# A cross-attention and expert kernel: first context chunk in parts, positions on GpSimd, last tile in halves, two reorderings

## The chip, the cores and the metric

One NeuronCore of a Trainium2 chip runs the whole program. The metric is device time in microseconds, lower is better. The engines are PE (matmul, with PEld its weight loads), DVE (vector), ACT (scalar and activation), POOL (GpSimd) and SP, which here only issues DMAs. Each engine works through its own instructions in order, and waits on semaphores for the others.

## The reference, cut to what matters

B = 8 sequences of S = 128 rows and E = 512 columns; H = 32 query heads and 8 key heads of 128; three experts, two of which are chosen per sequence. Everything is float32.

```python
def reference(x, ctx, pos, mask, g_xattn, g_ffn, Wq, Wk, Wv, Wo, gate_w, gate_b, w1, b1, w2, b2):
    x = x + tanh(g_xattn) * attention(layernorm(x), ctx, ctx, pos, mask)   # Wq, Wk, Wv, Wo
    x = x + tanh(g_ffn) * experts(layernorm(x))
    return x

def attention(query, key, value, position_ids, mask):
    q, k, v = query @ Wq, key @ Wk, value @ Wv          # 32, 8 and 8 heads of 128
    cos, sin = tables[position_ids]                      # 512 positions
    q, k = q * cos + rotate_half(q) * sin, k * cos + rotate_half(k) * sin
    scores = q @ k.T / sqrt(128), masked                 # each key head serves 4 query heads
    return softmax(scores) @ v @ Wo

def experts(h):
    # softmax over 3 gate logits (from h and the ratio of mean |h| of its rows from 38 on to that of the first 38)
    # the top two scores, normalised to sum 1, weigh the outputs of the two experts
    # that the sequence's first row ranks highest
    # expert e: f_e(h @ w1[e] + b1[e]) @ w2[e] + b2[e], with f = tanh, gelu, silu
```

## The kernel before, in words

Each float32 operand is split into a high part (rounded, by ACT) and a low part (the remainder, by DVE or POOL), and each product is three matmuls: high by high, low by high, high by low. `_hi` names the ACT copies, `_lo` the subtractions. Every engine's order is written out by hand; semaphores count finished steps.

*First stage.* The context comes as eight chunks `ctx_in[k // EC, k % EC]`, transposed on the host; a chunk is 128 partitions by 512 columns, four sequences of 128 rows. SP loads them with `c_load`, four into `rows`, and the later four into the same places once `c_lo` says that they are free. Between them it loads chunks of the weights into four places of `wraw` with `w_load`, which waits for `w_lo`; the first weight chunk is on ACT's queue. Positions follow the first chunk. PE first runs `BLANKS` matmuls on zeros, then `first_values` (L531): for each of the first four chunks c it adds to four PSUM banks, one per sequence; within chunk 0 it waits for `c_hi`, `w_hi` and `w0_half`, then `c_lo`, then `w_lo`. DVE makes the low parts of the eight context chunks and of the first eight weight chunks (L1282), and between the first and the second the four steps that turn positions into indices. POOL then gathers the rows of the rotary table with eight indirect DMAs (L1164).

*Projection tiles.* 27 tiles of keys and values (`TILE_ORDER`) follow. PE transposes the gathered tables at the first key tile: `rope_transpose(0)` and `(1)` ahead of it, `(2)` and `(3)` behind it. Transposes 2 and 3 wait for `rope_copy(0)` and `(1)` (ACT, L884), which free the two banks and which DVE's first rotation needs too. ACT walks the same tiles: from tile 2 on it copies one weight chunk per tile (`w_hi_to`, L842). Finished tiles are staged and stored to `k_scratch` and `v_scratch`; ACT's next copy into a staging place waits for that store. SP also loads x into `xacc`. At tile 19 the transposes of the normalised rows of x begin (`norm_row` on ACT, L858; `row_transpose` on PE).

*Main loop.* 64 units, a group g of four heads and a sequence b. In each one ACT copies a weight chunk (L961) and the rotated query of the unit before (L967), POOL makes their low parts (L1212, L1223). From unit 5 on PE forms score products (L647, L649) of a unit five back. For units up to `FILL` = 5 DVE adds the two halves of the rotation (L1403), later POOL does.

*Experts.* The first four items use dense results, and DVE selects between two experts' outputs (`pair_select`, L1653); `pair_transpose` on PE (L509) waits for `pair_lo_` of the item before, then `pair_hi_` (ACT, L1060) and `pair_lo_` (DVE, L1282) split it and `second_tile` multiplies it. `ranked_weights`, `weight_sums` and `slot_weights` are some twenty steps of DVE on 128 x 8 numbers that give the mixing weights, which `add_slot` needs (L1729). DVE's order there is written out: `pair_lo_(1)`, `ranked_weights`, `weight_sums`, `pair_select(4)`, `pair_lo_(2)`, `slot_weights`, `pair_lo_(3)`, `add_slot(0)`. At the end `second_tile(15)` is twelve matmuls of 512 columns into one bank, `add_slot(15)` adds them, and SP stores `out[7]` (L501).

## Time and profile before

| | |
|---|---|
| three timed runs, median | 699.56 us (699.53 to 700.69) |
| the profiled execution | 699.22 us, of which the span is 697.5 |
| PE busy | 689.6 us (99%) |
| DVE busy | 559.5 us (80%) |
| POOL, ACT busy | 400.9 us (57%), 361.2 us (52%) |
| DMA | 70.84 MB, mean 102 GB/s |

Times in the rows are microseconds from the start of the span. A row of the timeline is: start, length, engine, line, operation, what it writes and reads, shape, count, and in brackets the idle time ahead of it with what ended that. A busy PE is not a PE at its peak.

### The profile page before, as it was taken

The numbers are of one execution on the slowest core, as the hardware profiler recorded it, in microseconds if no ns is written. First come the engines' busy times: TensorE is split into PE (matmuls) and PEld (weight loads), VectorE is DVE, ScalarE is ACT, GpSimd is POOL, SyncE is SP. The second block draws the span as 40 slices with busy tenths as digits, with TensorE's granted clock in tenths as the row PEclk, the third lists the DMA queues.
The fourth block names the chain that finished last, engine by engine and source line by source line (L and its number), as shares of the span: only waits on it lengthen the run. The fifth ranks groups of instructions, "written<-read, shape, count | busy, mean of one in ns | idle before, by whom it ended". The sixth has DMA issues, their size and how long they took to land.

```text
span 697.5 us, 11568 instructions
## 1 busy us (share of the span) xinstructions
PE 689.6 (99%) x3479; PEld 578.6 (83%) x3479; DVE 559.5 (80%) x951; ACT 361.2 (52%) x961; POOL 400.9 (57%) x345
## 2 busy tenths in 40 slices
PE   9999999999999999999999999999999999999998
PEld 7788888888888888888888888888888888778886
DVE  5688787887887888888888888888888898687785
ACT  5525534545545545545545545545545578664521
POOL 5688865666666666666666666666666655240000
PEclk9999999999999999999999999999999999999999
DMA  8897564332232232222222222222232422230001
GB/s 265 309 317 310 188 220 141 107 88 63 62 92 62 60 92 62 60 85 66 60 82 70 60 82 69 60 85 66 60 80 73 123 89 77 62 91 31 1 31 60
DMA packets 65071, 70.84 MB, mean 102 GB/s; under 512 B 7680, under 2 KB 41472, under 8 KB 65024
## 3 DMA queue, kind: packets, MB, share of 16 engines
q1 hardware_dynamic: 64496, 68.98, 31.6%
q0 software_dynamic: 384, 1.05, 0.5%
q8 instruction: 19, 0.31, 0.2%
q10 hardware_dynamic: 144, 0.26, 0.1%
q14 instruction: 28, 0.23, 0.1%
HBM read 51.40 MB, written 18.87 MB: 101 GB/s over the span
## 4 chain that ended last, share of the span: by engine, by line
PE 89%; DVE 4%; ACT 3%; DMA 3%; issue 1%; POOL 0%; SPq 0%; DVEq 0%; ACTq 0%
PE q L298 30%; PE y L288 29%; PE o L665 6%; PE q L288 6%; PE s L647 5%; PE pt L509 4%; PE s L649 2%; PE o L288 2%; PE pt L288 2%; DMA wraw<-in_L_xattn_Wk 1%; PE s L509 1%; PE s L288 1%; DMA rows<-ctx_t 1%; DVE big L1282 1%; DVE split L1282 1%; ACT big L842 1%
## 5 line engine op out<-in xcount | busy, mean ns | idle before, releaser
L288 PE MATMUL y<-big,split 128*128 128x512 f32 (+1 forms) x864 | 209.3, 391 | 0.2
L288 PEld LDWEIGHTS y<-big,split 128*128 128x128 f32 x864 | 161.1, 188 | 33.8 <-DVE split L1282 0.6
L298 PE MATMUL q<-xT_hi,big 128*128 128x512 f32 x512 | 174.8, 403 | 0.0
L1220 POOL TENSOR_TENSOR roped<-rot 128x512 f32<-128x512 f32 x58 | 75.0, 1293 | 102.4 <-DVE rot L1308 102.4
L967 ACT ACTIVATE big<-roped 128x512 fp32r<-128x512 f32 x63 | 40.0, 634 | 143.4 <-POOL roped L1220 135.1
L298 PEld LDWEIGHTS q<-xT_hi,big 128*128 128x128 f32 x512 | 96.2, 188 | 19.1
L981 ACT ACTIVATE prob<-scores,nmax 128x128 f32<-128x128 f32 x256 | 99.8, 391 | 20.6 <-DVE nmax L1440 20.5
L1234 POOL TENSOR_TENSOR prob<-prob,prec 128x512 f32<-128x512 f32 x64 | 66.6, 1040 | 61.3 <-DVE prec L1445 61.3
L298 PE MATMUL q<-xT_lo,big 128*128 128x512 f32 x256 | 99.6, 389 | 0.0
L1223 POOL TENSOR_TENSOR big<-roped,big 128x512 fp32r<-128x512 f32 x63 | 81.5, 1294 | 10.7 <-ACT big L967 10.7
L1212 POOL TENSOR_TENSOR big<-wraw,big 128x512 fp32r<-128x512 f32 x64 | 83.0, 1298 | 0.0
L1445 DVE RECIPROCAL prec<-psums 128x4 f32<-128x4 f32 x64 | 11.4, 178 | 66.0 <-ACT prob L981 65.8
L647 PE MATMUL s<-kv,big 128*128 128x256 f32 x256 | 62.5, 322 | 0.4 <-POOL big L1223 0.4
L950 ACT ACTIVATE split<-o 128x512 fp32r<-128x512 f32 x57 | 34.0, 597 | 55.2 <-PE o L665 55.1
L649 PE MATMUL s<-kv,big 128*128 128x128 f32 x256 | 57.0, 223 | 0.0
L1170 POOL TENSOR_TENSOR big<-wraw,big 128x512 fp32r<-128x512 f32 x32 | 41.0, 1291 | 27.3 <-ACT big L842 27.3
L1304 DVE TENSOR_TENSOR rot<-q,rope 128x512 f32<-128x512 f32 x72 | 49.1, 682 | 8.2 <-PE q L298 5.2
L298 PEld LDWEIGHTS q<-xT_lo,big 128*128 128x128 f32 x256 | 48.4, 189 | 8.7
L665 PE MATMUL o<-split,kv 128*128 128x512 f32 x192 | 54.3, 391 | 0.0
L1449 DVE SCALAR_TENSOR_TENSOR xacc<-y,gates,xacc 128x512 f32<-128x512 f32 x64 | 47.9, 748 | 4.6 <-PE y L288 0.7
L647 PEld LDWEIGHTS s<-kv,big 128*128 128x128 f32 x256 | 48.2, 188 | 3.3 <-POOL big L1223 0.8
L649 PEld LDWEIGHTS s<-kv,big 128*128 128x128 f32 x256 | 48.8, 191 | 2.5
(200 smaller groups left out, 1275.0 us busy)
## 6 DMA issues: line engine op xcount, KB each, us to landing
wraw<-in_L_xattn_Wq SPq DMA_DIRECT2D x32, 256.0 KB, 3.1
wraw<-in_L_xattn_Wo SPq DMA_DIRECT2D x32, 256.0 KB, 2.9
kv<-k_scratch SPq DMA_DIRECT2D x64, 128.0 KB, 2.5
kv<-v_scratch SPq DMA_DIRECT2D x64, 128.0 KB, 2.7
v_scratch<-split SPq DMA_DIRECT2D x12, 512.0 KB, 4.0
wraw<-in_L_ffn_w SPq DMA_DIRECT2D x24, 256.0 KB, 2.9
k_scratch<-split SPq DMA_DIRECT2D x10, 512.0 KB, 3.5
k_scratch<-kv SPq DMA_DIRECT2D x6, 512.0 KB, 3.5
```

The costliest lines, as they stand in the source:

```text
L288: mm = pe.matmul(bank_[:, :], stationary(s, c), moving(m, c), start=(c == 0 and n == 0), stop=(c == EC - 1 and n == 2))
L298: mm = pe.matmul(bank_[:, :].rearrange("p (b t) -> p b t", b=BH), weights[s][:, c, h * P:(h + 1) * P], source[m][:, half * BH:(half + 1) * ...
L647: pe.matmul(sbanks[:, 2 * h * P:(2 * h + 2) * P], q[0], kv[:, bs % NKV, 0:2, :].rearrange("p m k -> p (m k)"), start=True, stop=False)
L649: mm = pe.matmul(sbanks[:, 2 * h * P:(2 * h + 1) * P], q[1], kv[:, bs % NKV, 0, :], start=False, stop=True)
L665: mm = pe.matmul(obank[:, :], kv[:, bs % NKV, 2 + s, :], split[:, 1, m, :], start=(n == 0), stop=(n == 2))
L981: a = act.activation(prob[:, 0, h * P:(h + 1) * P], scores[:, h * P:(h + 1) * P], ACT.Exp, bias=nmax[:, turn, h:h + 1], accum_out=psums[:, ...
L1212: pool.tensor_tensor(buf[1][:, b % EC, :], wraw[:, b % NW, :], buf[0][:, b % EC, :].bitcast(F32), ALU.subtract).then_inc(w_lo, 1)
L1220: pool.tensor_tensor(roped[:, :], rot[:, 0, :], rot[:, 1, :], ALU.add).then_inc(q_roped, 1)
L1223: pool.tensor_tensor(q_split(1, bq // BH, bq % HG), roped[:, :], q_split(0, bq // BH, bq % HG).bitcast(F32), ALU.subtract).then_inc(q_lo, 1)
L1234: pool.tensor_tensor(heads(prob[:, 1, :]), heads(prob[:, 0, :]), prec[:, turn, :].unsqueeze(2).to_broadcast([P, HG, P]), ALU.mult).then_in ...
L1304: dve.tensor_tensor(to[:, 0, :], bank_[:, :], table(0, 0, D), ALU.mult)
L1449: dve.scalar_tensor_tensor(out=xacc[:, b3, :], in0=ybank[b3 % 2][:, :], scalar=gates[:, 0:1], in1=xacc[:, b3, :], op0=ALU.mult, op1=ALU.ad ...
```

## The change

- `BLANKS` is 7 instead of 9. Context chunk 0 comes in two DMAs of 256 columns, and ACT copies it in two halves, `c0_half` and `c_hi`. DVE alone copies the first weight chunk, and splits it ahead of the context chunk. PE's order in chunk 0 becomes: high parts of sequences 0 and 1, high by low of the same, then 2 and 3, then the low context parts.
- Chunks 4 to 7 are loaded into `xacc[:, 0:4]` instead of behind the first four. The loads of x into these places wait for the matching `c_lo`.
- The positions' DMA and the four index steps move to POOL, the DMA behind its first memset.
- `rope_copy(0)` and `(1)` move from ACT's tile 4 to tile 2, ahead of the weight chunk copied there.
- In units up to `FILL` ACT copies the query ahead of the weight chunk.
- `pair_select(4)` and `pair_lo_(2)` move ahead of `ranked_weights` and `weight_sums`.
- The last second tile is computed, added and stored in two halves of 256 columns, the first store on ACT's queue.

```diff
-BLANKS = 9
+BLANKS = 7
@@ sync
             def c_load(k):
-                if k >= NROW:
-                    sp.wait_ge(c_lo, k - NROW + 1)
-                sp.dma_start(rows[:, k % NROW, :], ctx_in[k // EC, k % EC]).then_inc(c_in[k % NROW], 16)
-
-            for k in range(EC):
+                sp.dma_start(staged(k), ctx_in[k // EC, k % EC].rearrange("p (b t) -> p b t", b=BH)
+                             ).then_inc(c_in[k], 16)
+
+            sp.dma_start(rows[:, 0, 0:2 * P], ctx_in[0, 0][:, 0:2 * P]).then_inc(c0_in, 16)
+            sp.dma_start(rows[:, 0, 2 * P:4 * P], ctx_in[0, 0][:, 2 * P:4 * P]).then_inc(c_in[0], 16)
+            for k in range(1, EC):
                 c_load(k)
-                if k >= 1:
-                    w_load(k, w_chunks[k]).then_inc(w_in[k % NW], 16)
-                else:
-                    sp.dma_start(posi[:, :], pos).then_inc(pos_in, 16)
+                w_load(k, w_chunks[k]).then_inc(w_in[k % NW], 16)
...
                 if m < B:
+                    if m < PIECES - NROW:
+                        sp.wait_ge(c_lo, NROW + m + 1)
                     sp.dma_start(xacc[:, m, :], x[m]).then_inc(x_in[m], 16)
...
-            for b in range(B):
+            for b in range(B - 1):
...
-            sp.wait_ge(out_done, 16 * B)
+            sp.wait_ge(f_acc, 2 * B)
+            sp.dma_start(out[B - 1][:, 256:512], xacc[:, B - 1, 256:512]).then_inc(out_done, 16)
+            sp.wait_ge(out_done, 16 * (B + 1))
@@ tensor, first_values
-                    pe.wait_ge(c_hi, c + 1)
                     pe.wait_ge(w_hi, c + 1)
                     if c == 0:
-                        pe.wait_ge(w0_half, 1)
+                        pe.wait_ge(c0_half, 1)
+                        part(c, 0, 0, 0)
+                        part(c, 1, 0, 0)
+                        pe.wait_ge(w_lo, c + 1)
+                        part(c, 0, 0, 1)
+                        part(c, 1, 0, 1)
+                        pe.wait_ge(c_hi, c + 1)
+                        part(c, 2, 0, 0)
+                        part(c, 3, 0, 0)
+                        part(c, 2, 0, 1)
+                        part(c, 3, 0, 1)
+                        pe.wait_ge(c_lo, c + 1)
+                        for b in range(BH):
+                            part(c, b, 1, 0)
+                        continue
+                    pe.wait_ge(c_hi, c + 1)
...
+            def last_second_tile(n):
+                j = 2 * B - 1
+                pe.wait_ge(pair_lo, j + 1)
+                for hf in range(2):
+                    pe.wait_ge(f_acc, j - 3 + hf)
+                    to = (obank, ybank[0])[hf]
+                    for c in range(EC):
+                        w = [big[:, bass.ds(n, 1), m, c * 512 + hf * 256:c * 512 + (hf + 1) * 256].rearrange(
+                            "p n k -> p (n k)") for m in range(2)]
+                        for k, (a, m) in enumerate(PASSES):
+                            mm = pe.matmul(to[:, 0:256], pair_at(j)[:, a, c * P:(c + 1) * P], w[m],
+                                           start=(c == 0 and k == 0), stop=(c == EC - 1 and k == 2))
+                    mm.then_inc((last_mm, f2)[hf], 1)
@@ scalar
-            c_hi_(0)
-            act.wait_ge(w_in[0], 16)
-            act.activation(w_target(0)[0][0][:, 0, 0:256], wraw[:, 0, 0:256], ACT.Copy).then_inc(w0_half, 1)
+            act.wait_ge(c0_in, 16)
+            act.activation(piece(0, 0)[:, 0:2, :], staged(0)[:, 0:2, :], ACT.Copy).then_inc(c0_half, 1)
+            act.wait_ge(c_in[0], 16)
+            act.activation(piece(0, 0)[:, 2:4, :], staged(0)[:, 2:4, :], ACT.Copy).then_inc(c_hi, 1)
...
-                if m == BH:
+                if m == 2:
                     rope_copy(0)
                     rope_copy(1)
...
+                if past > FILL:
+                    weight_hi()
                 if has(1):
                     ...
                     act.activation(q_split(0, bq // BH, bq % HG), roped[:, :], ACT.Copy).then_inc(q_hi, 1)
+                if past <= FILL:
+                    weight_hi()
...
+            act.wait_ge(last_acc, 1)
+            act.dma_start(out[B - 1][:, 0:256], xacc[:, B - 1, 0:256]).then_inc(out_done, 16)
@@ gpsimd (the four steps are those taken from vector)
             pool.memset(xT[0][:, 0, :, :].bitcast(F32), 0.0).then_inc(blank_ok, 1)
+            pool.dma_start(posi[:, :], pos).then_inc(pos_in, 16)
...
+            pool.wait_ge(pos_in, 16)
+            pool.tensor_copy(posf[:, 0, :], posi[:, :]).then_inc(pos_step, 1)
...
@@ vector
-            dve.tensor_copy(w_target(0)[0][0][:, 0, 256:512], wraw[:, 0, 256:512]).then_inc(w_hi, 1)
+            dve.tensor_copy(w_target(0)[0][0][:, 0, :], wraw[:, 0, :]).then_inc(w_hi, 1)
+            w_lo_(0)
+            dve.wait_ge(c0_half, 1)
             c_lo_(0)
...
+            pair_select(4)
+            pair_lo_(2)
             ranked_weights()
             weight_sums()
-            pair_select(4)
-            pair_lo_(2)
...
-            add_slot(2 * B - 1)
+            for hf in range(2):
+                dve.wait_ge((last_mm, f2)[hf], (1, 2 * B)[hf])
+                dve.wait_ge(f_bias, B * NX)
+                at = slice(hf * 256, (hf + 1) * 256)
+                dve.scalar_tensor_tensor(out=xacc[:, B - 1, at], in0=(obank, ybank[0])[hf][:, 0:256],
+                                         scalar=weight[:, 0, B - 1:B], in1=xacc[:, B - 1, at],
+                                         op0=ALU.mult, op1=ALU.add).then_inc((last_acc, f_acc)[hf], 1)
```

## Rows read from the trace of the kernel before

**Rows 1.** The page's busy line: time, share of the span, instructions of each engine.
```profile
PE 689.6 (99%) x3479; PEld 578.6 (83%) x3479; DVE 559.5 (80%) x951; ACT 361.2 (52%) x961; POOL 400.9 (57%) x345
```

**Rows 2.** Timeline of the start (columns as told above).
```profile
1.39 4.21 PE L562 MATMUL o<-xT_hi 128*128 128x512 f32 x9 [1.39 <-POOL xT_hi L1144]
...
4.30 0.63 ACT L868 ACTIVATE big<-rows 128x512 fp32r<-128x512 f32 x1 [1.77 <-DMA rows<-ctx_t]
4.50 0.29 DVE L1318 CAST big<-wraw 128x256 fp32r<-128x256 f32 x1 [4.50 <-DMA wraw<-in_L_xattn_Wv]
...
5.39 1.07 PE L531 MATMUL y<-big 128*128 128x512 f32 x2
...
5.68 5.51 SPq L410 DMA_DIRECT2D rows<-ctx_t  x4
...
7.23 0.62 PE L531 MATMUL s<-big 128*128 128x512 f32 x2
...
7.69 0.62 PE L531 MATMUL y<-big 128*128 128x512 f32 x2
```

**Rows 3.** Timeline of the rope tables; then POOL's gathers, by their line.
```profile
23.68 0.58 ACT L884 ACTIVATE rope<-pt 128x512 f32<-128x512 f32 x1
...
24.41 0.63 PE L509 MATMUL pt<-ident,prob 128*128 128x128 f32 x4 [0.91 <-ACT rope L884]
...
L1164 POOL DMA_INDIRECT rot<-rope_rows,posi x4: 946/982/1194, 7.2 to 11.3; - x4
...
DMA to landing us min/median/max: 4.0/4.5/6.4
```

**Rows 4.** Timeline around the first normalised rows of x.
```profile
54.73 0.63 ACT L877 ACTIVATE kv<-roped 128x512 fp32r<-128x512 f32 x1 [2.90 <-DMA k_scratch<-kv]
...
62.21 1.52 ACT L858 ACTIVATE rows<-xacc,nmr,rstd 128x512 f32<-128x512 f32 x2 [0.58 <-DVE nmr L1368]
...
63.60 0.60 PE L509 MATMUL pt<-ident,rows 128*128 128x128 f32 x4
```

**Rows 5.** Timelines of DVE, ACT and PE around the first score product.
```profile
103.24 1.21 DVE L1403 TENSOR_TENSOR roped<-rot 128x512 f32<-128x512 f32 x1
...
106.22 0.63 ACT L961 ACTIVATE big<-wraw 128x512 fp32r<-128x512 f32 x1 [2.54 <-DMA wraw<-in_L_xattn_Wq]
...
108.79 0.38 PE L647 MATMUL s<-kv,big 128*128 128x256 f32 x1 [0.36 <-POOL big L1223]
...
109.07 0.33 PE L647 MATMUL s<-kv,big 128*128 128x256 f32 x1
...
109.30 0.34 PE L647 MATMUL s<-kv,big 128*128 128x256 f32 x1
```

**Rows 6.** Timelines of POOL, DVE, ACT and PE around the ranking.
```profile
617.14 2.55 POOL L1170 TENSOR_TENSOR big<-wraw,big 128x512 fp32r<-128x512 f32 x2 [1.22 <-ACT big L842]
...
618.19 2.17 DVE L1564 TENSOR_TENSOR scores<-scores 128x8 f32<-128x8 f32 x8
...
620.44 0.58 ACT L1060 ACTIVATE split<-s 128x512 fp32r<-128x512 f32 x1
...
621.58 0.68 DVE L1282 TENSOR_TENSOR split<-s,split 128x512 fp32r<-128x512 f32 x1
...
622.40 0.63 PE L509 MATMUL s<-ident,prob 128*128 128x128 f32 x4 [0.60 <-DVE split L1282]
622.42 0.89 DVE L1564 TENSOR_TENSOR scores<-scores 128x8 f32<-128x8 f32 x7
...
625.63 0.60 PE L509 MATMUL s<-ident,rows 128*128 128x128 f32 x4
```

**Rows 7.** Timeline of the end; then its window (time, engines' busy, clock, DMA share).
```profile
691.28 2.88 PE L288 MATMUL o<-big,split 128*128 x12
...
694.27 0.75 DVE L1729 SCALAR_TENSOR_TENSOR xacc<-o,scores,xacc 128x512 f32<-128x512 f32 x1 [1.97 <-PE o L288]
...
694.00:697.50 3.50, 0.16 (x1) 0.00 (x0) 0.75 (x1) 0.00 (x0) 0.00 (x0) 1.00 0.20 75
```

More of the change, by code:

```diff
@@ L155, in bank_user @@
             return n - 4 if n < 3 * BH + 2 else n - 2
-        c_in = [sem(f"c_in{k}") for k in range(NROW)]
+        c_in = [sem(f"c_in{k}") for k in range(PIECES)]
         c_hi, c_lo = sem("c_hi"), sem("c_lo")
+        c0_in, c0_half = sem("c0_in"), sem("c0_half")
         x_in = [sem(f"x_in{b}") for b in range(B)]
@@ L165, in build @@
         w_in = [sem(f"w_in{k}") for k in range(NW)]
-        w_hi, w_lo, w0_half = sem("w_hi"), sem("w_lo"), sem("w0_half")
+        w_hi, w_lo = sem("w_hi"), sem("w_lo")
         pool_const, ident_ok, blank_ok = sem("pool_const"), sem("ident_ok"), sem("blank_ok")
@@ L200, in build @@
         b1_in, b2_in = sem("b1_in"), sem("b2_in")
+        last_mm, last_acc = sem("last_mm"), sem("last_acc")
         f_z, f_fn, f_sel, f_t = sem("f_z"), sem("f_fn"), sem("f_sel"), sem("f_t")
@@ L273, in staged @@
         def staged(k):
-            return rows[:, k % NROW, :].rearrange("p (b t) -> p b t", b=BH)
+            return (rows[:, k, :] if k < NROW else xacc[:, k - NROW, :]).rearrange("p (b t) -> p b t", b=BH)
         def heads(ap):
@@ L833, in _ @@
             second_tile(2 * B - 2, n)
-            second_tile(2 * B - 1, second_pick(2 * B - 1))
+            last_second_tile(second_pick(2 * B - 1))
         @block.scalar
@@ L866, in c_hi_ @@
             def c_hi_(k):
-                act.wait_ge(c_in[k % NROW], 16 * (k // NROW + 1))
+                act.wait_ge(c_in[k], 16)
                 act.activation(piece(0, k), staged(k), ACT.Copy).then_inc(c_hi, 1)
@@ L958, in unit, with weight_hi @@
                         act.wait_ge(k_proj, 2 * B)
-                buf = wb[par] if b < EC else wa[1 - par]
-                act.wait_ge(w_in[b % NW], (g * 2 + ((W_A + b) // NW + 1)) * 16)
-                act.activation(buf[0][:, b % EC, :], wraw[:, b % NW, :], ACT.Copy).then_inc(w_hi, 1)
+                def weight_hi():
+                    buf = wb[par] if b < EC else wa[1 - par]
+                    act.wait_ge(w_in[b % NW], (g * 2 + ((W_A + b) // NW + 1)) * 16)
+                    act.activation(buf[0][:, b % EC, :], wraw[:, b % NW, :], ACT.Copy).then_inc(w_hi, 1)
+                if past > FILL:
+                    weight_hi()
                 if has(1):
@@ L1159, in _ @@
                                pattern=[[0, P]], channel_multiplier=-1).then_inc(pool_const, 1)
+            pool.wait_ge(pos_in, 16)
+            pool.tensor_copy(posf[:, 0, :], posi[:, :]).then_inc(pos_step, 1)
+            pool.wait_ge(pos_step, 1)
+            pool.tensor_scalar(posf[:, 1, :], posf[:, 0, :], 0.0, float(MAX_POS), ALU.is_lt, ALU.mult
+                              ).then_inc(pos_step, 1)
+            pool.wait_ge(pos_step, 2)
+            pool.tensor_tensor(posf[:, 2, :], posf[:, 0, :], posf[:, 1, :], ALU.add).then_inc(pos_step, 1)
+            pool.wait_ge(pos_step, 3)
+            pool.tensor_scalar(posi[:, :], posf[:, 2, :], 0.0, float(MAX_POS - 1), ALU.max, ALU.min
+                              ).then_inc(pos_ok, 1)
             pool.wait_ge(pos_ok, 1)
@@ L1317, in _ @@
             dve.wait_ge(w_in[0], 16)
-            dve.tensor_copy(w_target(0)[0][0][:, 0, 256:512], wraw[:, 0, 256:512]).then_inc(w_hi, 1)
+            dve.tensor_copy(w_target(0)[0][0][:, 0, :], wraw[:, 0, :]).then_inc(w_hi, 1)
+            w_lo_(0)
+            dve.wait_ge(c0_half, 1)
             c_lo_(0)
-            dve.wait_ge(w0_half, 1)
-            w_lo_(0)
-            dve.wait_ge(pos_in, 16)
-            dve.tensor_copy(posf[:, 0, :], posi[:, :]).then_inc(pos_step, 1)
-            dve.wait_ge(pos_step, 1)
-            dve.tensor_scalar(posf[:, 1, :], posf[:, 0, :], 0.0, float(MAX_POS), ALU.is_lt, ALU.mult
-                              ).then_inc(pos_step, 1)
-            dve.wait_ge(pos_step, 2)
-            dve.tensor_tensor(posf[:, 2, :], posf[:, 0, :], posf[:, 1, :], ALU.add).then_inc(pos_step, 1)
-            dve.wait_ge(pos_step, 3)
-            dve.tensor_scalar(posi[:, :], posf[:, 2, :], 0.0, float(MAX_POS - 1), ALU.max, ALU.min
-                              ).then_inc(pos_ok, 1)
-            for k in range(1, EC):
+            c_lo_(1)
+            w_lo_(1)
+            for k in range(2, EC):
                 c_lo_(k)
```

## The prediction, made before the changed kernel ran

> **What bounds the kernel now.** I read four views, in this order. The page's busy line comes first: PE is busy for 99% of the span, DVE for 80%, nothing else is near [rows 1]. Next comes the list of what PE waited for: next to nothing. Beside the wait ahead of its first instruction and one at the end of the main loop, which the change does not touch, it names three short stalls, and the change touches all three [rows 3, 5, 6]. So almost nothing can be won or lost except where PE starts, where it stops, and at these three. Then I read the timelines around the five places, and last the work after PE's last matmul.
>
> A reading rule for the rows: matmuls are pipelined. A pair of 512 columns shows 0.62, but the next pair starts 0.46 later [rows 2], so one step is 0.23 and a row overhangs by about 0.16. An idle time measured from a row's end is short by that much: the stalls of 0.91, 0.36 and 0.60 are really 1.07, 0.52 and 0.76 us.
>
> The profiled execution took 699.22 us, 1.7 more than its span; the three timed runs have a median of 699.56. The sum is made against 699.22.
>
> **Part by part.**
>
> *Start.* Nine blank matmuls run from 1.39 and the first real one starts at 5.39, directly behind them [rows 2]: 0.44 each, half the later rate, so the clock was at the lower of its two levels. The first context chunk lands at 4.30, the first weights at 4.50 [rows 2]. Seven blanks end 0.88 earlier, at 4.51. Then PE waits for the copy of half a chunk (ACT; between half and all of its 0.63, I take 0.40) and for the whole first weight copy, now all DVE's: 0.29 for half of it [rows 2], so up to 0.58. From 4.30 to 4.50 that gives 4.8 to 5.1, and PE at 4.9 to 5.2. PE gains 0.2 to 0.5 us of start, but at half rate: 0.1 to 0.25 of work, and about 0.1 because its first pair no longer takes 1.07. I take 0.25; bounds 0 and 0.5. The low part of the weights comes a split (0.68, [rows 6]) after the copy, at 5.8 at most; two matmuls at the lower rate cover that. The later chunks keep their places in SP's queue, since the second half takes the slot of the positions. Chunks 4 to 7 go to xacc without waiting; the x rows that now wait for c_lo are issued after all eight chunks are done. If they were not, each would stop everything behind it on SP.
>
> *Positions on POOL.* Four DVE instructions leave; DVE only waited there, so nothing is gained. On POOL the DMA and the four steps stand ahead of eight gathers. These start at 7.2 and step by 1.3, so the last is issued at 16.3 and lands a median 4.5 later, near 20.8 [rows 3]. PE will want it at about 23.0. The trace shows no such chain on POOL. Its nearest rows: an issue of 0.95 to 1.2, landings of 4.0 to 6.4 [rows 3], and 1.28 for a full 128x512 step [rows 6], so 0 to 1.28 for one of 8 columns. Issued at 1.3, the chain ends between 5.3 and 12.9, where DVE's ended just before 7.2. I take 7.0 (landing 4.5, steps of 0.3, since 8 columns are nearer to nothing than to 512): no shift, 2.2 us of cover. Cost 0, with a tail (below).
>
> *Rope copies at tile 2.* ACT reaches them at 23.68, behind the weight copies of two more tiles; PE stands until 24.41 [rows 3]. Moved ahead, they need only the first two rope transposes, so they run while PE works on the first key tile. They push the copies of weight chunks 8 and 9 back by up to 1.1 us; POOL splits these, and SP's later loads wait for POOL. What hides it: SP's four context loads 4 to 7 take 5.51 us now, because each waits for c_lo [rows 2]; without the waits the key weights behind them are issued up to 4 us sooner, and ACT gets to tile 2 over 1 us sooner. If that cover is gone, POOL's split slips by up to 1.1 us, which PE needs only several tiles later. Gain 1.07, at least the row's 0.91. Next in line is DVE's first rotation, which starts that much sooner too.
>
> *Query copies ahead of weights.* In unit 4 ACT stands idle for a weight DMA until 106.22, copies that chunk, and only then copies the query, although DVE had it ready by 104.45; POOL's low part follows, and PE's first score product starts at 108.79 [rows 5]. Swapped, the query copy runs at 104.5 (0.64), POOL's part (1.28) ends near 106.5, and PE wants it at 108.27. Gain 0.52, at least 0.36; 1.8 us of slack remain. In unit 4 the weight copy is bound by its DMA and loses nothing; in units 1 to 3 it now waits for the query, but POOL, next in its chain, takes the query first anyway.
>
> *Ranking behind the selection.* PE stalls at 622.40 because pair_lo_(2) starts at 621.58, behind twelve tiny ranking steps and a selection [rows 6]. After the change DVE selects at 618.19, then waits for ACT's copy, which ends at 621.02 whatever DVE does. pair_lo_(2) starts at 621.05: gain 0.53. But the ranking now comes behind it and ahead of pair_lo_(3), for which PE's next transposes (625.63) wait. From 618.19 to the selection it took 2.76 us (621.58 less 0.63). Its first eight steps took 2.17, where seven of that size later took 0.89; the 1.0 too much ended as POOL's two subtractions did, at 619.69 [rows 6]. POOL has no work after them, so the ranking should then take 1.8: 621.05 + 0.6 + 1.8 = 623.45, slot weights 1.15 (as now, up to 623.31) to 624.6, pair_lo_(3) to 625.3, PE at 625.45 where it would be ready at 625.1. So 0.18 of the 0.53 remains. With the full 2.76 the edit loses 0.8. By the Trainium skill (GPSIMD Engine Reference, Key points) GpSimd shares its SBUF interfaces with VectorE and collides with its instructions that have two SBUF inputs; by that rule the surplus was such a collision and the sum keeps its 0.18; were it the steps' own time, the edit would cost 0.8.
>
> *Last tile in halves.* Now: twelve matmuls from 691.28, DVE's add at 694.27 for 0.75, then the store, whose DMA takes 0.20 of a 3.5 us window, 0.7 [rows 7]. After: 24 matmuls of 256 columns, each with its own weight load. The score products, a 256 and a 128 with two loads per 0.23 [rows 5], give 0.115 for one, so 2.76 against 12 x 0.227 = 2.72: PE ends within 0.05 of now. The first half's add and its store (ACT's queue, idle) lie under the second half's matmuls. The last add has half the columns: 0.38 to 0.75, I take 0.48, with a fixed part of 0.2. The last store has half the bytes: 0 to 0.35 saved, I take 0.3. Together 0.5; bounds 0 and 0.7.
>
> Sum: 0.25 + 1.07 + 0.52 + 0.18 + 0.5 = 2.5 us: 699.2 becomes 696.7, or 697.05 against the median. I predict 696.9, with 696.2 to 697.6 as its own range.
>
> **Rivals.**
>
> *The lead is given back while the DMA queues set the pace.* PE's first row transposes, at 63.60, need ACT's first normalised row, out at about 63.0 [rows 4]: slack 0.57. That chain goes back over DVE to an ACT copy that waited 2.90 us for a store of keys to land [rows 4]. If those stores don't move earlier, 1.3 - 0.57 = 0.75 of the lead is lost: 697.6. For it: the queues are what is waited for there. Against: the loads ahead of those stores start 1 us or more sooner.
>
> *The clock rises later.* With seven blanks PE pauses for about 0.4 us ahead of the first product. Now the higher rate is there by 7.23 [rows 2]. Each us that it comes later costs half a us; 3 us later give 698.4. The Trainium skill (TensorE: Matmul & The Clock Gate, Why this matters for your kernels) asks for unbroken activity to reach the higher level, which speaks against dropping blanks. The kernel before has no such pause, so its rows can't show it.
>
> *Slower: the gathers come late.* With POOL's chain 6 us later than DVE's (12.9), the last gather lands at 26.8, PE resumes at 26.9 instead of 24.41, and the other parts (1.2) don't make that up: 699.2 + 2.5 - 1.2 = 700.5. Slower than before from 4.8 us of shift on. Against: it takes the dearest end of each row.
>
> *The edits don't do what they say.* Other waits take the place of the three stalls; start and end alone remain: 698.5.
>
> **How the numbers follow.** Forecast 0.60; lead given back 0.15; clock 0.10; gathers late 0.06; little done 0.09. Runs of this kernel can tell 0.2%, 1.4 us. Faster by more: forecast, lead given back, half of the clock and a little of the last, 0.81; same 0.13; slower 0.06. The range goes from 696.0 (start and end at their upper bounds) to 698.6 (clock, little done).
>
> **What would show it.** Right: PE's list of waits without the ACT rope and POOL low-part entries; the first real product near 5.0; DVE's last add in two rows, the last about 0.48; two short waits at the pair transposes instead of one long one. Wrong: PE waiting for row transposes near 62 or for gathers near 23, or half-rate steps beyond 7.

## The result and the profile after

The kernel after takes 696.88 us, the median of 6 executions (696.56 to 697.30), beside 699.54 for the kernel before: a ratio of 0.9955, 95% interval 0.9942 to 0.9968. The profiled execution took 696.56, its span is 694.8; before it was 699.22 and 697.5.

The page's busy line, where [rows 1] stood for before, and then the whole list of what PE waited for:

```profile
PE 689.3 (99%) x3489; PEld 579.4 (83%) x3489; DVE 558.0 (80%) x948; ACT 361.1 (52%) x961; POOL 404.5 (58%) x350
```
```profile
PE o L581 <- POOL xT_hi L1187: 1.4, 1, 1.4
PE pt L513 <- POOL prob L1288: 1.1, 3, 0.5
```

PE's work is the same and ends 2.7 us earlier. Of the list of before only the two entries are left that the change does not touch; the three stalls of [rows 3, 5, 6] are gone from it.

The timeline of the start, for [rows 2] (SP's row is from the view of its queue):

```profile
1.38 3.36 PE L581 MATMUL o<-xT_hi 128*128 128x512 f32 x7 [1.38 <-POOL xT_hi L1187]
3.85 0.42 ACT L928 ACTIVATE big<-rows 128x256 fp32r<-128x256 f32 x1 [1.31 <-DMA rows<-ctx_t]
4.13 0.43 DVE L1372 CAST big<-wraw 128x512 fp32r<-128x512 f32 x1 [4.13 <-DMA wraw<-in_L_xattn_Wv]
4.61 2.08 PE L535 MATMUL y<-big 128*128 128x512 f32 x4
6.48 1.31 PE L535 MATMUL s<-big 128*128 128x512 f32 x4
...
4.61 2.07 SPq L410 DMA_DIRECT2D xacc<-ctx_t  x4
...
6.93 1.12 POOL L1218 DMA_INDIRECT rot<-rope_rows,posi  x1 [0.29 <-POOL posi L1214]
```

The first real product comes 0.78 sooner, but four take 2.08 and the next four 1.31: steps of 0.43 up to 6.9, where before steps of 0.23 began near 6.3 (the trace's record of the granted clock reads 1.00 from 6.2 before, from 7.0 after). The four context loads stand in SP's queue from 4.61 to 6.68 instead of 5.68 to 11.19. GpSimd's first gather is issued at 6.93.

The rope tables, for [rows 3], and the stage of [rows 4]:

```profile
20.06 0.60 ACT L918 ACTIVATE rope<-pt 128x512 f32<-128x512 f32 x1 [1.06 <-PE pt L513]
...
23.05 0.60 PE L513 MATMUL pt<-ident,prob 128*128 128x128 f32 x4
...
51.42 0.61 DVE L1410 TENSOR_SCALAR rstd<-mv 128x8 f32<-128x8 f32 x1
...
53.15 0.63 ACT L911 ACTIVATE kv<-roped 128x512 fp32r<-128x512 f32 x1 [2.52 <-DMA k_scratch<-kv]
...
60.64 1.52 ACT L892 ACTIVATE rows<-xacc,nmr,rstd 128x512 f32<-128x512 f32 x2 [0.58 <-DVE nmr L1413]
...
62.37 0.60 PE L513 MATMUL pt<-ident,rows 128*128 128x128 f32 x4
```

The rope copies are over 1.9 us before PE wants them. The wait for a store of keys is still there (2.52, was 2.90), but it ends 1.6 us sooner, and PE's row transposes come 1.23 sooner.

The first score product, for [rows 5]:

```profile
103.32 0.63 ACT L1006 ACTIVATE big<-roped 128x512 fp32r<-128x512 f32 x1 [0.86 <-DVE roped L1448]
...
105.31 0.63 ACT L997 ACTIVATE big<-wraw 128x512 fp32r<-128x512 f32 x1 [1.36 <-DMA wraw<-in_L_xattn_Wq]
...
107.04 0.28 PE L666 MATMUL s<-kv,big 128*128 128x256 f32 x1
```

The ranking, for [rows 6]:

```profile
618.56 0.58 ACT L1101 ACTIVATE split<-s 128x512 fp32r<-128x512 f32 x1
619.17 0.69 DVE L1336 TENSOR_TENSOR split<-s,split 128x512 fp32r<-128x512 f32 x1 [2.10 <-ACT split L1101]
619.78 1.08 DVE L1609 TENSOR_TENSOR scores<-scores 128x8 f32<-128x8 f32 x8
620.00 0.63 PE L513 MATMUL s<-ident,prob 128*128 128x128 f32 x4
...
622.62 0.69 DVE L1336 TENSOR_TENSOR split<-s,split 128x512 fp32r<-128x512 f32 x1
...
623.46 0.63 PE L513 MATMUL s<-ident,rows 128*128 128x128 f32 x4
```

The long stall has become two short ones. PE is 2.4 us ahead of the kernel before at 620.00 and 2.2 at 623.46; the matmul step ahead of each is 0.25 and 0.24 too long.

The end, for [rows 7]:

```profile
689.11 1.59 PE L780 MATMUL o<-big,split 128*128 x12
...
690.54 1.60 PE L780 MATMUL y<-big,split 128*128 x12
...
692.18 0.48 DVE L1827 SCALAR_TENSOR_TENSOR xacc<-y,scores,xacc 128x256 f32<-128x256 f32 x1 [0.95 <-PE y L780]
692.69 0.33 SPq L505 DMA_DIRECT2D out<-xacc  x1
```

From the tile's first matmul to the end of the span it is 694.8 - 689.11 = 5.7 us, where it was 697.5 - 691.28 = 6.2.

### The profile page after: what moved, and what is told of

The parts are those of the page before. It is cut to its first block, busy times and chain, and to the rows that moved or that the text cites. A ratio compares the mean times of both kernels' runs of the same rounds, so it can differ in the third digit from the quotient of the medians.

```text
span 694.8 us, 11598 instructions
## 1 busy us (share of the span) xinstructions
PE 689.3 (99%) x3489; PEld 579.4 (83%) x3489; DVE 558.0 (80%) x948; ACT 361.1 (52%) x961; POOL 404.5 (58%) x350
## 4 chain that ended last, share of the span: by engine, by line
PE 96%; DVE 2%; ACT 1%; POOL 0%; issue 0%; DVEq 0%; POOLq 0%
PE y L290 31%; PE q L300 31%; PE q L290 7%; PE o L684 6%; PE s L666 5%; PE pt L513 4%; PE s L668 2%; PE pt L290 2%; PE s L513 1%; PE o L290 1%; PE s L290 1%; PE y L535 1%; PE s L535 1%; PE o L581 0%; ACT prob L1022 0%; DVE split L1336 0%
## 5 line engine op out<-in xcount | busy, mean ns | idle before, releaser
L668 PEld LDWEIGHTS s<-kv,big 128*128 128x128 f32 x256 | 48.8, 191 | 2.5
L1359 DVE TENSOR_TENSOR rot<-q,rope 64x512 f32<-64x512 f32 x72 | 49.9, 692 | 1.0
```

The source lines that it names most:

```text
L668: mm = pe.matmul(sbanks[:, 2 * h * P:(2 * h + 1) * P], q[1], kv[:, bs % NKV, 0, :], start=False, stop=True)
L1359: dve.tensor_tensor(to[0:HALF, 1, :], bank_[HALF:D, :], table(1, HALF, D), ALU.mult)
```

## The experiments

Parts of 0.3 us are smaller than the scatter of one execution, so each run is read in two ways. The first is the place of PE: when the same matmul starts in this trace and in that of the kernel after. Differences in us, positive is later than in the kernel after (whose own times are in the heading):

| | 41st product 14.89 | rope transposes 23.05 | row transposes 62.37 | first score 107.04 | pair transposes 620.00 | next pair 623.46 |
|---|---|---|---|---|---|---|
| before | 0.07 | 1.36 | 1.23 | 1.75 | 2.39 | 2.18 |
| e1 rope copies back | -0.41 | -0.29 | -0.15 | -0.16 | 1.06 | 1.02 |
| e2 weights first | 0.10 | 0.12 | 0.14 | 0.53 | 0.64 | 0.65 |
| e3 ranking first | 0.22 | 0.24 | 0.26 | 0.26 | 0.83 | 0.58 |
| e4 last tile whole | -0.47 | -0.47 | -0.35 | -0.35 | 0.92 | 0.88 |
| e5 nine blanks | 0.67 | 0.67 | 0.67 | 0.67 | 0.69 | 0.69 |
| e6 context waits | -0.14 | -0.13 | 1.25 | 1.25 | 4.07 | 4.02 |
| e7 positions on DVE | 0.30 | 0.29 | 0.03 | 0.02 | 0.02 | 0.03 |
| e8 copy earlier | -0.44 | -0.45 | -0.38 | -0.38 | -0.61 | -0.85 |
| e9 rope and context | 0.22 | 1.00 | 1.12 | 1.11 | 1.12 | 1.13 |
| e10 waits, statistics | -0.39 | 0.12 | 0.53 | 0.60 | 3.40 | 3.36 |
| e11 copy, statistics | -0.44 | -0.45 | -0.77 | -0.77 | 0.51 | 0.25 |
| e12 start back | -0.10 | -0.10 | -0.09 | -0.08 | 1.19 | 1.14 |

The first column scatters with the moment of the clock's rise. The jumps of 1.2 to 2.8 between 107 and 620 (e1, e4, e6, e10, e11, e12) are a fall of the clock near 603, which came in some executions of nearly every kernel; what counts is the change from column to column apart from it. The second reading is the time; since that fall makes an execution 1 to 3 us longer, the median of the executions with a mean granted clock of 1.00 stands beside the median of all (an execution without a record of its clock reads 1.00 too).

| | all: median us (n) | ratio to before, 95% | clock 1.00: median us (n) |
|---|---|---|---|
| before | 699.54 (6) | 1 | in three rounds of runs 699.13 (8), 699.67 (8), 699.14 (14) |
| after | 696.88 (6) | 0.9955, 0.9942 to 0.9968 | 696.69 (4) |
| e1 | 697.16 (6) | 0.9951, 0.9932 to 0.9970 | 696.26 (3) |
| e2 | 698.34 (12) | 0.9979, 0.9966 to 0.9991 | 697.42 (4) |
| e3 | 697.78 (9) | 0.9966, 0.9953 to 0.9980 | 697.06 (3) |
| e4 | 697.74 (12) | 0.9967, 0.9954 to 0.9980 | 697.25 (4) |
| e5 | 696.72 (7) | 0.9959, 0.9944 to 0.9973 | 696.72 (7) |
| e6 | 698.53 (12) | 0.9990, 0.9977 to 1.0003 | 697.68 (7) |
| e7 | 696.41 (12) | 0.9959, 0.9949 to 0.9970 | 696.38 (9) |
| e8 | 696.19 (6) | 0.9956, 0.9939 to 0.9973 | 696.13 (5) |
| e9 | 697.95 (11) | 0.9981, 0.9970 to 0.9993 | 697.72 (8) |
| e10 | 698.48 (12) | 0.9983, 0.9974 to 0.9992 | 697.52 (4) |
| e11 | 696.28 (5) | 0.9951, 0.9938 to 0.9963 | 695.95 (2) |
| e12 | 697.46 (5) | 0.9965, 0.9952 to 0.9978 | 696.72 (2) |

The kernel before itself moves by half a us in the last column from round to round, so a difference of that size there shows nothing by itself. By the intervals only e6, e9 and e10 are apart from the kernel after; for the other runs the trace has to decide.

**e1, rope copies back at tile 4.**

```diff
-                if m == 2:
+                if m == BH:
                     rope_copy(0)
                     rope_copy(1)
```

> The kernel after with one part undone: ScalarE's rope copies 0 and 1 stand at tile 4 again. Theory (the copies' place was the whole cause of PE's stall at 24.41 in the kernel before): PE stands about 1.07 us at the rope transposes again, from about 23.3 to 24.4, later stages keep the loss, time +1.07, near 697.95. A narrower form: the 0.2 us that PE lost at the query tile near 54 in the kernel after came with the lead; then it goes away and the net is +0.87. Rival 1 (the DMA queues of the key stage set the pace, the lead is given back at the row transposes near 62 either way): only +0.3. Rival 2 (the earlier loads alone brought the copies forward): 0, no stall.

ACT and PE of this run at the rope tables:

```profile
22.03 0.58 ACT L918 ACTIVATE rope<-pt 128x512 f32<-128x512 f32 x1
22.51 0.59 ACT L918 ACTIVATE rope<-o 128x512 f32<-128x512 f32 x1
22.76 0.63 PE L513 MATMUL pt<-ident,prob 128*128 128x128 f32 x4
```

ACT copies 1.65 us sooner than before (23.68, [rows 3]) although its order is the old one, and PE has no stall in its list (one step of 0.33 instead of 0.23). The table gives 0.12 at the rope transposes. Of 0.14 behind them, 0.07 to 0.12 is what e4 and e8 lose there too, with their rope copies at tile 2. So the theory of 1.07 falls and rival 2 holds: the move of the rope copies is worth about 0.1 us here, and something else in the change brought them forward.

**e6, context chunks 4 to 7 behind `c_lo` again.**

```diff
             def c_load(k):
-                sp.dma_start(staged(k), ctx_in[k // EC, k % EC].rearrange("p (b t) -> p b t", b=BH)
-                             ).then_inc(c_in[k], 16)
+                if k >= NROW:
+                    sp.wait_ge(c_lo, k - NROW + 1)
+                sp.dma_start(rows[:, k % NROW, :], ctx_in[k // EC, k % EC]).then_inc(c_in[k % NROW], 16)
...
-                    if m < PIECES - NROW:
-                        sp.wait_ge(c_lo, NROW + m + 1)
```

> The kernel after with one part undone: the context chunks 4 to 7 go through the four row buffers again and so wait on SP for c_lo; the rest stays, the rope copies at tile 2 included. It tests what the prediction named as the cover of the rope copies. Theory (the cover is wanted only in part): the key weights are issued 3 to 4 us later, ScalarE reaches tile 2 about 1 us later, the rope copies and the weight splits behind them slip, and PE loses 0 to 0.3 at the key tiles. Rival (the earlier loads carry the lead through the key stage): PE waits for row transposes near 62 or for the key tiles, 0.75 to 1.1 of the lead is given back, near 697.8.

SP's queue; ACT's wait for the store of keys; PE's stall:

```profile
5.91 5.01 SPq L412 DMA_DIRECT2D rows<-ctx_t  x4
10.97 10.01 SPq L407 DMA_DIRECT2D wraw<-in_L_xattn_Wk  x7
...
54.84 0.63 ACT L910 ACTIVATE kv<-roped 128x512 fp32r<-128x512 f32 x1 [2.97 <-DMA k_scratch<-kv]
55.30 0.97 PE L300 MATMUL q<-big 128*128 128x512 f32 x3 [1.38 <-DVE prob L1361]
```

The rope transposes still come at -0.13, without a stall: here the rope copies at tile 2 remove it. (Not in every execution: e10, below, has the same order up to tile 11, and there PE loses 0.51 in short waits between the 41st product and the rope transposes.) But PE then waits 1.54 us at 55.3 (1.38 and the 0.16 by which a row overhangs the next start), and is 1.25 behind from there on, as the kernel before was (1.23). ACT's store wait stands at 54.84, as before (54.73, [rows 4]), not at 53.15. The rival holds, with the wait at another matmul than the one it named: without the earlier loads the whole lead is given back. Time +1.0 at a full clock, and the intervals are apart.

**e9, both undone.**

```diff
-                if m == 2:
+                if m == BH:
                     rope_copy(0)
...
+                if k >= NROW:
+                    sp.wait_ge(c_lo, k - NROW + 1)
```

> Both parts that act on the rope stall undone together: rope copies at tile 4 and context chunks 4 to 7 behind c_lo in the row buffers. With the rope copies back alone PE had no stall near 24 (lead over the kernel after within 0.3 everywhere up to 600 us), with the context waits back alone it had none there either but stood 1.54 us at the query tile at 55.3. Theory (either part alone takes the rope stall away, and what the key stage then gives back is set by the context loads): here the stall of about 1.07 near 24 is back, the one near 55 is 0.2 or less, PE is 1.1 to 1.4 us behind the kernel after from 55 on, time near that of the run with the context waits alone (697.7 in its runs with a full clock). Rival (the two losses are separate): both stalls show and the time is near 698.8.

```profile
8.62 0.73 PE L534 MATMUL y<-big 128*128 128x512 f32 x2 [0.60 <-ACT big L875]
...
17.59 1.61 PE L290 MATMUL y<-big 128*128 128x512 f32 x6 [0.51 <-DVE split L1335]
```

The same wait in e2, which has no context waits:

```profile
8.50 0.73 PE L535 MATMUL y<-big 128*128 128x512 f32 x2 [0.44 <-ACT big L876]
```

The wait at 8.6 says nothing of the two parts undone, as e2 has it too; and at the 41st product e9 is only 0.22 behind. The split at 17.6 costs 0.67, and 1.00 behind PE came to the rope tables too late to show the stall expected near 24. But its place is 1.12 behind at 62 and the time that of e6 (697.72 and 697.68 at a full clock). With the context waits PE is 1.1 to 1.25 late at the row transposes in e6, in e9 and before; the place of the rope copies changes only where it waits.

**e10, what the stall at 55 hangs on.** Context waits as in e6, and DVE's statistics of x rows 4 and 5 at tile 11:

```diff
-LN_AT = (7, 11, 13, 14)
+LN_AT = (7, 11, 14)
+LN_ROWS = ((0, 1), (2, 3, 4, 5), (6, 7))
```

> Context waits back, and VectorE's statistics of x rows 4 and 5 moved from tile 13 to tile 11, where VectorE stood idle for 1.58 us. It asks what the stall at the query tile near 55 hangs on. Theory (VectorE's four statistics in a row, 48.1 to 51.2 in the kernel after, hold the rotation back that PE waits for): the rotation starts up to 1.5 us sooner, the stall of 1.54 falls to 0 to 0.3, and the loss against the kernel after is 0 to 0.3, time near 697.0. Rival (the stores of keys and values set the pace there whatever VectorE does): the stall stays at 1.2 or more, or a like one shows within 10 us behind it, time near 697.7.

```profile
54.56 0.63 ACT L911 ACTIVATE kv<-roped 128x512 fp32r<-128x512 f32 x1 [2.89 <-DMA k_scratch<-kv]
...
62.91 0.66 PE L513 MATMUL pt<-ident,rows 128*128 128x128 f32 x4 [0.59 <-ACT rows L892]
```

The stall at 55 is gone and a new one of 0.75 (0.59 and the overhang) stands at the row transposes. PE is 0.53 behind there instead of 1.25, so the statistics were the last link at 55; behind them the chain over the stores, still at 54.56, takes its share back. Neither theory has it whole. In time the gain over e6 is not resolved (697.52 against 697.68).

**e2, weights ahead of the query.**

```diff
-                if past > FILL:
-                    weight_hi()
+                weight_hi()
                 if has(1):
...
-                if past <= FILL:
-                    weight_hi()
```

> The kernel after with one part undone: in every unit of the prologue the weight copy stands ahead of the query copy again. Theory: ScalarE waits for the weight DMA with the query ready behind it, PE's first score product stands about 0.52 us again, time +0.52, near 697.4. Rival (in the kernel after the weight DMA lands earlier because the lead moved the loads): ScalarE's wait is gone or short, 0 to +0.15.

```profile
105.00 0.63 ACT L997 ACTIVATE big<-wraw 128x512 fp32r<-128x512 f32 x1 [2.41 <-DMA wraw<-in_L_xattn_Wq]
105.54 0.61 ACT L1005 ACTIVATE big<-roped 128x512 fp32r<-128x512 f32 x1
106.23 1.29 POOL L1274 TENSOR_TENSOR big<-roped,big 128x512 fp32r<-128x512 f32 x1 [3.42 <-ACT big L1005]
107.57 0.39 PE L666 MATMUL s<-kv,big 128*128 128x256 f32 x1 [0.23 <-POOL big L1274]
```

The old chain is back: 0.39 at the first score product and 0.11 at the second, from 0.14 to 0.64 in PE's place. The theory's 0.52 holds.

**e3, ranking ahead of the selection.**

```diff
+            ranked_weights()
+            weight_sums()
             pair_select(4)
             pair_lo_(2)
-            ranked_weights()
-            weight_sums()
```

> The kernel after with one part undone: the ranking stands ahead of the selection and pair_lo_(2) again. Theory: VectorE's first eight ranking steps lie beside GpSimd's last subtractions again and take 2.17 instead of 1.08, PE stands about 0.75 us ahead of the third pair transposes instead of 0.25 and 0.24, time +0.27, near 697.15. Rival 1 (the steps cost the same in either place, GpSimd or not): the eight steps take about 1.1 in the old place, the stall is 0.2 to 0.3 at one transpose, time -0.2. Rival 2 (with the lead the subtractions of GpSimd lie elsewhere): one stall of 0.5, time 0.

```profile
615.58 2.55 POOL L1224 TENSOR_TENSOR big<-wraw,big 128x512 fp32r<-128x512 f32 x2 [1.22 <-ACT big L876]
...
616.62 2.17 DVE L1609 TENSOR_TENSOR scores<-scores 128x8 f32<-128x8 f32 x8
...
620.83 0.63 PE L513 MATMUL s<-ident,prob 128*128 128x128 f32 x4 [0.61 <-DVE split L1336]
```

Beside GpSimd's subtractions the eight steps take 2.17 again; in the new place, behind them, 1.08. PE stands 0.77 once, and its place goes from 0.30 (at 603) over 0.83 to 0.58: the reordering is worth 0.28. The theory holds.

**e8, the copy that VectorE waits for.** In the kernel after VectorE stood 2.10 us for ACT's copy, which stood behind the activation of item 5.

```diff
             w_expert_hi(W_D + 19)
+            pair_hi_(2)
             pair_act(5)
-            pair_hi_(2)
             pair_hi_(3)
```

> The kernel after with one step more: ScalarE copies the third pair's transposes (pair_hi_(2)) ahead of the activation of item 5 instead of behind it. In the kernel after VectorE waited 2.10 us for that copy, which ended at 619.14 although PE's transposes were done by 617.2. Theory: the copy ends near 617.8, pair_lo_(2) near 618.5, the ranking fits ahead of pair_lo_(3), both short stalls at the pair transposes (0.25 and 0.24) go, time -0.5, near 696.4. Rival (the activation of item 5, now later, is what the sixth selection waits for): the stalls move to a later pair, 0.

```profile
616.82 0.60 ACT L1101 ACTIVATE split<-s 128x512 fp32r<-128x512 f32 x1 [1.01 <-PE s L513]
617.45 0.69 DVE L1336 TENSOR_TENSOR split<-s,split 128x512 fp32r<-128x512 f32 x1 [0.79 <-ACT split L1101]
619.39 0.60 PE L513 MATMUL s<-ident,prob 128*128 128x128 f32 x4
622.61 0.60 PE L513 MATMUL s<-ident,rows 128*128 128x128 f32 x4
```

Both short stalls are gone: PE's place improves by 0.23 and 0.24, 0.47 in all, and keeps it. The time is 0.56 lower than the kernel after at a full clock, 0.7 in the median of all; the two intervals overlap, so it is the trace that shows the gain.

**e11, both improvements.** e8, and the statistics moved as in e10.

```diff
+LN_AT = (7, 11, 14)
+LN_ROWS = ((0, 1), (2, 3, 4, 5), (6, 7))
...
+            pair_hi_(2)
             pair_act(5)
-            pair_hi_(2)
```

> The kernel after with the earlier copy of the third pair's transposes, and with the statistics of x rows 4 and 5 moved from tile 13 to tile 11. Theory: the stall of 0.25 at the query tile near 54 goes as well, time 0.25 below the run with the copy alone, 695.9 in runs with a full clock, 0.75 below the kernel after. Rival 1 (VectorE has no room at tile 11): a stall of 0.3 or more near 43 to 46, time the same as with the copy alone. Rival 2 (the stores set the pace behind it): the lead is gone again by the row transposes near 62.

The stall at 54 goes: 0.32 between rope and row transposes, kept until 603, and no stall in its place. Then the clock fell in the profiled execution; from one pair to the next PE gains 0.26 behind it, where e1 and e4 gain 0.04. The two edits would be worth 0.32 + 0.47 (e8) = 0.8 us if they add, which no single trace shows. Two executions at a full clock, 695.63 and 696.28, are too few to show it in time.

**e4, last tile whole.**

```diff
-            last_second_tile(second_pick(2 * B - 1))
+            second_tile(2 * B - 1, second_pick(2 * B - 1))
...
-            for hf in range(2):
-                dve.wait_ge((last_mm, f2)[hf], (1, 2 * B)[hf])
...
+            add_slot(2 * B - 1)
```

> The kernel after with one part undone: the last pair's second tile in one piece of 512 columns, one add, one store. Theory: the last add takes 0.75 instead of 0.48 and the store that ends the span moves twice the bytes, time +0.5, near 697.4. Rival (a store's time is fixed and not its bytes): only the add's 0.27 less PE's 0.08, +0.2.

```profile
689.99 2.88 PE L290 MATMUL o<-big,split 128*128 x12
...
692.98 0.75 DVE L1770 SCALAR_TENSOR_TENSOR xacc<-o,scores,xacc 128x512 f32<-128x512 f32 x1 [1.97 <-PE o L290]
```

From the first matmul of the tile to the end of the span (696.2): 6.2 us again, against 5.7 in halves. The theory's 0.5 holds; the time moves the same way (+0.56 at a full clock), but is not resolved.

**e5, nine blanks; e12, the whole start undone.**

```diff
-BLANKS = 7
+BLANKS = 9
```

> The kernel after with BLANKS = 9 and so without PE's pause ahead of the first product. In the kernel after the first product came at 4.61 and the higher clock level about 0.74 us later than in the kernel before, and the lead at 16.7 was 0.12 where I had reckoned 0.25. Theory (the pause moved the rise back): the first product comes near 5.35, the higher level near 6.2 as before, and the lead at 16.7 is 0.1 to 0.2 all the same: the gain of the earlier start and the later rise cancel, time within 0.1. Rival (the rise comes at a moment of its own, whatever the blanks): the higher level comes at a time between 6.2 and 7 that does not go with the blanks, and with a rise near 6.96 the time is +0.25 to +0.35.

e12 has this and the first chunk in one load and one copy:

```diff
-            sp.dma_start(rows[:, 0, 0:2 * P], ctx_in[0, 0][:, 0:2 * P]).then_inc(c0_in, 16)
-            sp.dma_start(rows[:, 0, 2 * P:4 * P], ctx_in[0, 0][:, 2 * P:4 * P]).then_inc(c_in[0], 16)
+            c_load(0)
...
-                        pe.wait_ge(c0_half, 1)
-                        part(c, 0, 0, 0)
-                        part(c, 1, 0, 0)
...
+                        pe.wait_ge(w0_half, 1)
```

> The kernel after with the start undone: the first context chunk whole, its copy and the first weight copy shared as before, nine blanks; positions stay on GpSimd, chunks 4 to 7 stay without waits. Theory (the parts of the first chunk are worth what the earlier first product gives at the lower clock): first product near 5.3 instead of 4.6 to 4.8; compared at a like moment of the clock's rise PE is 0.25 to 0.45 us later by 16 us, time +0.25 to +0.45. Rival (later weights and chunks set PE's pace at 8 to 9 us anyway, as two runs with an early rise showed): the difference is gone by 16 us, time within 0.1.

When the record of the granted clock first reads 1.00, and when PE starts the 41st product:

| blanks | run | clock 1.00 from | 41st product |
|---|---|---|---|
| 7 | e8 | 4.7 | 14.45 |
| 7 | e4, e11 | 5.7 | 14.41, 14.45 |
| 7 | e1, e10 | 5.8, 6.0 | 14.47, 14.50 |
| 7 | e6, after | 6.6, 7.0 | 14.75, 14.89 |
| 7 | e3 | 7.4 | 15.10 |
| 9 | e12 | 5.7 | 14.79 |
| 9 | before | 6.2 | 14.96 |
| 9 | e5 | 7.6 | 15.56 |

(e2 and e9 have no such record, and e7 starts differently.) The rise scatters over 2.7 us with seven blanks and over 1.9 with nine, and does not go with them: e5 expected it near 6.2 and found it at 7.6, its latest. A rise 1 us later costs about 0.4 (14.43 at 5.7, 15.10 at 7.4); one earlier than 5.7 gave nothing (14.45 at 4.7). At the same rise nine blanks are 0.36 later (14.79 against 14.43 at 5.7); e5, chunk in halves and nine blanks, lies with them, so it is the blanks that count. That the halves are what makes room for dropping two is argued: in e12 the copies that the whole chunk's first product waits for end at 5.30, and no run has seven blanks with the whole chunk. So e5's theory falls, and its rival holds in the trace; e12's theory holds by this table (0.36). In time neither run is resolved: e5's median equals that of the kernel after, and e12 has two executions at a full clock.

**e7, positions on VectorE.**

```diff
-            pool.dma_start(posi[:, :], pos).then_inc(pos_in, 16)
+            sp.dma_start(posi[:, :], pos).then_inc(pos_in, 16)
...
-            pool.tensor_copy(posf[:, 0, :], posi[:, :]).then_inc(pos_step, 1)
...
             c_lo_(0)
+            dve.wait_ge(pos_in, 16)
+            dve.tensor_copy(posf[:, 0, :], posi[:, :]).then_inc(pos_step, 1)
```

> The kernel after with one part undone: positions are loaded by SP behind the second half of the first chunk and worked on by VectorE between its first two chunk splits. Theory: gathers start within 0.5 us of now and land before PE wants them, VectorE's four steps and its wait for the load lie in time it has, time within 0.1. Rival (without its old idle time VectorE holds the splits of chunk 1 back while it waits for the load): PE's first products of chunk 1 slip, +0.2 to +0.5.

GpSimd's first gather is issued at 6.93, as in the kernel after, and PE is within 0.03 of it from 62 on. But PE is not level all along. At the 41st product PE is 0.30 behind; the clock's rise, 0.19 later in this run, accounts for 0.08 of that at 0.4 per us, and part of the rest is a wait of 0.11 at 9.0, in the first products of chunk 1. So the rival's slip is there in part. It is made up near 54, where the kernel after loses 0.32 and this run nothing: VectorE's step of 8 columns took 0.61 at 51.42 in the kernel after and 0.17 here, at 51.75. The theory of no difference holds for the time; the 0.3 by which it is lower at a full clock is not resolved and has no place in the trace.

## Why the prediction was right, and where it was not

The sum by PE's place, before less after, column by column: start 0.07; to the rope transposes 1.29; to the row transposes -0.13; to the first score product 0.52; at the next product 0.11 and to 603 us 0.02; to the two pair transposes 0.51 - 0.21 = 0.30; the rest of the span 0.5. Together 2.7, against 2.5 forecast. That the time came within 0.02 us of the forecast is luck: the parts missed by -0.18, +0.22, -0.13, +0.13 and +0.12, and the executions of one kernel are 0.7 apart.

- **Start: mis-sized both ways.** The step put 0.25. In this pair of traces it is 0.07, since the clock rose 0.74 later; at the same rise it is 0.36 (e12). The rival of the later rise had the price about right (0.4 per us for half a us) but the cause wrong: with seven blanks and a short pause (0.05 to 0.3 us ahead of the first product) PE got the higher level as early as 4.7, with nine and none as late as 7.6. The Trainium skill's unbroken activity (TensorE: Matmul & The Clock Gate, Why this matters for your kernels) would have put the early rises with the nine blanks; these runs show no such order.
- **Positions: right.** GpSimd's chain ended at 6.64, forecast 7.0, and its eight gathers cost PE nothing; e7's first gather is no sooner. Two misses offset each other: the load landed by 4.7 where 5.8 was put, and the four steps took 1.95 where 1.2 was put.
- **Rope copies: the step that failed.** "Gain 1.07, at least the row's 0.91" was booked on the move to tile 2, with the earlier context loads as what hides its cost. It is the other way round. With the loads alone (e1) the stall is gone but for 0.1; with the move alone (e6) the stall goes too, but the key stage gives 1.38 back. The loads move SP's key weights from 11.2 to 6.7 and the first store chains with them, and this is what lasts. Put side by side, from the 41st product to the row transposes: with the early loads PE loses no more than 0.26 against the kernel after, although the copies did not move (e1); with the late loads it loses 0.90 to 1.39, the copies moved or not (e6 1.39, e9 0.90, before 1.16). Of the 1.29 between the traces 1.07 is the stall of [rows 3], sized as forecast, and 0.13 was lost at 16.7 to 16.9, where e9 and e10 lose time too. By which links the loads carry the lead to the row transposes is argued from these times; only e10 tests one of them. The prediction had seen both halves, ACT at tile 2 "over 1 us sooner" and the rival that the lead is given back where the stores set the pace, but priced the loads at nothing of their own. And where it had PE lose something without that cover, it named POOL's weight split; e6 shows PE waiting for DVE's rotation, and e10 the store chain behind that.
- **The lead through the key stage:** forecast 0, measured -0.13. PE loses 0.32 near 54 to a rotation that stands behind four statistics and a step of 8 columns which took 0.61 at 51.42. Moving two of the statistics takes the loss away (e11), and so does the same step at 0.17 with all four in place (e7).
- **Query copies: right.** 0.52 forecast; 0.52 at the first score product and 0.11 at the second between the traces, 0.39 and 0.11 in e2.
- **Ranking: right in kind, small in size.** 0.18 forecast, 0.30 between the traces and 0.28 in e3. Its chain went as put: PE gains first (0.51) and gives part back (0.21); the first eight steps fell from 2.17 to 1.08 once GpSimd was done. With the old order (before and e3) one of the eight took 1.14 to 1.15, until GpSimd's second subtraction ended. The trace agrees with the rule of the Trainium skill cited there (GPSIMD Engine Reference, Key points).
- **Last tile: right.** 0.5 forecast, 0.5 measured. A matmul of 256 columns took 0.120 against 0.115, so PE needs 24 x 0.120 = 2.88 and not 2.76, and the last add took the 0.48 assumed.

So the time fell on the forecast with one attribution wrong: a gain of 1.07 to 1.29 was booked on one edit and came from another, which the sum had priced at nothing.

## What to carry to other kernels

Where two edits of one change can both remove a stall, price each as if the other were not there, and ask of each what the next stage does with the lead; here either one removed the stall, and only one kept the lead. A stall at an engine that runs at 99% is a place, not a cause: the same late loads showed at 17.6, at 24.4, at 55.3 or at 62.9, whichever wait was last. And where the scatter of whole executions is as large as the parts, compare the start of the same matmul in two traces instead of the two times.

## What the runs showed of the hardware that was not expected

The clock's rise at the start came between 4.7 and 7.6 us from the start of the span in kernels with like starts. In six of the fourteen profiled executions the granted clock fell once more, near 603, each time 597.33 us after the record's rise. Windows of e1 and then of the kernel after (columns: time, busy PE, PEld, DVE, ACT, POOL with counts, granted clock, DMA share, GB/s):

```profile
600.00:603.00 3.00, 3.00 (x22) 2.53 (x22) 0.02 (x1) 0.00 (x0) 0.00 (x0) 1.00 0.25 91
603.00:606.00 3.00, 3.00 (x8) 2.31 (x9) 2.38 (x17) 2.22 (x4) 0.00 (x0) 0.53 0.00 0
```
```profile
600.00:603.00 3.00, 3.00 (x22) 2.56 (x21) 0.16 (x1) 0.01 (x1) 0.00 (x0) 1.00 0.25 91
603.00:606.00 3.00, 3.00 (x15) 2.46 (x15) 2.19 (x15) 2.03 (x3) 0.00 (x0) 1.00 0.00 0
```

PE did the same work ahead of it in both, was busy throughout, and then ran 8 matmuls where it else runs 15, at the lower of its two levels (1.2 GHz). At 620 us that has cost PE 1.2 to 1.3 us, and 2.8 in e6 and e10, where it lasted twice as long. What sets the moment of the rise, and why only these six fell, no run here tells.

And a tiny step of DVE can last as long as the GpSimd instruction beside it. GpSimd in the kernel after, then the step in e10:

```profile
50.71 1.29 POOL L1234 TENSOR_TENSOR split<-scores,split 128x512 fp32r<-128x512 f32 x1 [1.28 <-ACT split L911]
```
```profile
50.98 0.17 DVE L1410 TENSOR_SCALAR rstd<-mv 128x8 f32<-128x8 f32 x1
```

The same 128x8 step took 0.61 in the kernel after, from 51.42 until GpSimd's subtraction ended at 52.0, and 0.17 in e10, where none ran beside it. Not every such step does: at 618.39 in the kernel before one took 0.16 beside the same kind of subtraction.
